# Closing an attention head: scale the three v shares out of PSUM and sum in SBUF, in place of sum first and divide in SBUF

**Profile.** One profiled execution on the slowest core, in us unless ns is written; L12 is line 12 of the kernel. 1 busy time (PEld: TensorE's weight loads), 2 busy tenths in 40 slices (PEclk: granted clock), 3 DMA queues, 4 the chain that ended last, 5 costly groups with the idle time before them and its releaser, 6 DMA issues. The chain is left out here.

```text
span 2216.2 us, 41391 instructions
## 1 busy us (share of the span) xinstructions
PE 2060.4 (93%) x14952; PEld 1723.7 (78%) x14952; DVE 1590.0 (72%) x3464; ACT 1139.2 (51%) x2299; POOL 977.4 (44%) x1451
## 2 busy tenths in 40 slices
PE   6999967999999999879995999999999999999996
PEld 5777754776667676658884989889989998998895
DVE  6676746999999999837883566666666666666665
ACT  4434332666666666646663444444444544444443
POOL 3555532999999999978770000000000000000001
PEclk9999985999999999979996999999999999999999
DMA  6555457545454445138876011111111112111101
GB/s 208 182 180 183 152 183 165 137 110 136 111 135 113 134 113 150 48 122 301 310 268 184 1 58 53 58 58 53 53 58 58 34 39 58 53 58 58 53 20 34
DMA packets 145404, 248.26 MB, mean 112 GB/s; under 512 B 18224, under 2 KB 70512, under 8 KB 145072
## 3 DMA queue, kind: packets, MB, share of 16 engines
q1 hardware_dynamic: 135984, 220.45, 33.8%
q10 hardware_dynamic: 9216, 25.17, 2.9%
HBM read 146.31 MB, written 96.63 MB: 110 GB/s over the span
## 5 line engine op out<-in xcount | busy, mean ns | idle before, releaser
L645 POOL TENSOR_TENSOR b_p_lo<-b_prob 128x512 f16<-128x512 f32 (+3 forms) x736 | 594.2, 845 | 52.0 <-ACT b_prob L670 52.0
L670 ACT ACTIVATE b_prob<-b_ps_second 128x512 f32<-128x512 f32 (+3 forms) x768 | 376.0, 490 | 181.6 <-PE b_ps_second L787 154.0
L1493 ACT ACTIVATE k_raw<-e_ps_h,e_b_sb 128x256 f32<-128x256 f32 x512 | 240.7, 470 | 423.8 <-PE e_ps_h L1622 423.7
L1610 PEld LDWEIGHTS e_ps_h<-k_w,f_w 128*128 128x128 f32 x3072 | 403.4, 189 | 36.0 <-issue 12.0
L1610 PE MATMUL e_ps_h<-k_w,f_w 128*128 128x256 f32 x3072 | 409.8, 283 | 12.2 <-DMA e_z_lo<-zm_tiles 11.6
L1643 PE MATMUL e_ps_y<-f_w,e_h_hi 128*128 128x512 f32 x1024 | 362.8, 395 | 0.0
L787 PE MATMUL b_ps_second<-b_qT,b_kT 128*128 128x512 f32 (+3 forms) x768 | 327.3, 427 | 8.3 <-DMA b_qT<-b_stage 8.0
L1543 DVE TENSOR_TENSOR k_raw<-k_raw,k_x_in 128x256 f32<-128x256 f32 x256 | 107.9, 421 | 307.7 <-ACT k_raw L1493 307.7
L94 POOL TENSOR_TENSOR e_coef<-e_mean_var,k_norm_consts 128x1 f32<-128x1 f32 x32 | 8.7, 272 | 719.0 <-DVE e_mean_var L1580 719.0
L1502 ACT ACTIVATE e_h_hi<-k_raw 128x256 fp32r<-128x256 f32 (+1 forms) x512 | 266.4, 520 | 84.9 <-DVE k_raw L1545 84.9
L801 PEld LDWEIGHTS b_ps_ctx<-b_v,b_prob 128*128 128x128 bf16 x2304 | 183.5, 98 | 155.4 <-POOL b_p_lo L645 62.5
(11 more groups left out here) (152 smaller groups left out, 3572.9 us busy)
## 6 DMA issues: line engine op xcount, KB each, us to landing
qk_cols<-a_qk_sb SPq DMA_DIRECT2D x128, 256.0 KB
b_qT<-qk_cols SPq DMA_DIRECT2D x192, 128.0 KB, 3.1
b_kT<-qk_cols SPq DMA_DIRECT2D x192, 128.0 KB, 3.5
xnT_tiles<-c_xnT ACTq DMA_DIRECT2D x32, 512.0 KB, 4.2
k_w<-xnT_tiles SPq DMA_DIRECT2D x16, 1024.0 KB, 5.2
v_rows<-a_v_sb SPq DMA_DIRECT2D x32, 388.0 KB, 5.8
b_v<-v_rows SPq DMA_DIRECT2D x16, 776.0 KB, 4.8
a_x_sb<-x SPq DMA_DIRECT2D x16, 512.0 KB, 5.7
```

What stands on the lines that cost most here:

```text
L645: nc.gpsimd.tensor_tensor(p_lo[:, r, :w], prob[:, r, :w], high_half(r)[:, :w], ALU.subtract).then_inc(lo_by_pool, 1)
L670: nc.scalar.activation(prob[:, n % RP, :w], ps_second[:, n % SB, :w], ACT.Exp, scale=SCALE).then_inc(exp_ready, 1)
L1493: nc.scalar.activation(h[:, f % 2, k], ps_h[:, bank(t, f), 0:G], ACT.Gelu_apprx_tanh, bias=b1_sb[:, f:f + 1]).then_inc((h0_ready, h1_ready ...
L1610: nc.tensor.matmul(ps_h[:, b, 0:G], wts.w1[:, w_, c, cols], xT[:, u, :, x_, c], start=first, stop=False, skip_group_check=True)
```

**Timings so far.**

| quantity | before |
|---|---|
| time, median of 3 runs | 2217.09 us |
| time of the profiled execution | 2218.14 us |
| its span | 2216.2 us |
| heads are closed, by the profile | from 380.3 to 968 us |
| TensorE busy, whole span | 2060.4 us (93%) |
| VectorE busy, whole span | 1590.0 us (72%) |
| ScalarE busy, whole span | 1139.2 us (51%) |
| GpSimd busy, whole span | 977.4 us (44%) |
| L645, GpSimd, the low halves, 736 times | 594.2 us, 845 ns each |
| L721, VectorE, the reciprocal of a head, 128 times | 21.6 us, 168 ns each |

**Task.**

```python
x = x + layernorm(attn(layernorm(x)))      # the change acts in here
x = x + layernorm(ffn(layernorm(x)))       # experts with low-rank parts, top 2 of 8
# attn:
scores = jnp.einsum('bhqd,bhkd->bhqk', q, k) * SCALE
scores = jnp.where(tok_mask, scores, -inf)           # causal, by blocks
attn = softmax(scores, axis=-1)
ctx = jnp.einsum('bhqk,bhkd->bhqd', attn, v)
return ctx.reshape(B, T, C) @ w_o.T
```

**Change tried.** The sum of the three shares and the scaling change places. Before, a reduction reads 384 columns of PSUM into `parts` (128 columns), the reciprocal follows, and a product of `parts` and the reciprocal, both in SBUF, gives the context. After, the reciprocal comes first, then a product of all 384 columns in PSUM with the reciprocal gives `scaled` in SBUF, and a reduction of `scaled` gives the context. The wait for the last chunk moves to the reciprocal, and TensorE's wait ahead of taking an accumulator again moves from the reciprocal to the product. The three steps still stand in three successive chunk steps.

```diff
-        parts = s.sb("parts", [P, 2, GT, D])
+        scaled = s.sb("scaled", [P, 2, GT, 3 * D])
...
-            def add_parts(m):
+            def invert(m):
                 acc = ps_ctx[:, m % 2, 0:GT * VW].rearrange("p (t w) -> p t w", w=VW)
                 dve.wait_ge(pv_done, last_chunk(m) + 1)
-                nc.vector.tensor_reduce(parts[:, m % 2], acc[:, :, 1:VW].rearrange("p t (a d) -> p t d a", d=D), AX_X,
-                                        ALU.add).then_inc(parts_ready, 1)
-
-            def invert(m):
+                nc.vector.reciprocal(recip[:, m % 2], acc[:, :, 0]).then_inc(recip_ready, 1)
+
+            def divide(m):
                 acc = ps_ctx[:, m % 2, 0:GT * VW].rearrange("p (t w) -> p t w", w=VW)
-                nc.vector.reciprocal(recip[:, m % 2], acc[:, :, 0]).then_inc(recip_ready, 1)
-
-            def divide(m):
+                dve.wait_ge(recip_ready, m + 1)
+                nc.vector.tensor_tensor(scaled[:, m % 2], acc[:, :, 1:VW], recip[:, m % 2].unsqueeze(2).broadcast_to([P, GT, 3 * D]),
+                                        ALU.mult).then_inc(scaled_ready, 1)
+
+            def add_parts(m):
                 i, g, h = m // 8, m // 4 % 2, m % 4
-                dve.wait_ge(parts_ready, m + 1)
-                dve.wait_ge(recip_ready, m + 1)
+                dve.wait_ge(scaled_ready, m + 1)
                 if h == 0 and i >= 2:
                     dve.wait_ge(ctx_stored[NG * (i % 2) + g], 16 * (i // 2))
-                nc.vector.tensor_tensor(ctx_sb[:, i % 2, GT * g:GT * (g + 1), h * D:(h + 1) * D], parts[:, m % 2],
-                                        recip[:, m % 2].unsqueeze(2).broadcast_to([P, GT, D]), ALU.mult).then_inc(ctx_ready, 1)
+                nc.vector.tensor_reduce(ctx_sb[:, i % 2, GT * g:GT * (g + 1), h * D:(h + 1) * D],
+                                        scaled[:, m % 2].rearrange("p t (a d) -> p t d a", d=D), AX_X, ALU.add).then_inc(ctx_ready, 1)
...
-                for back, step in enumerate((add_parts, invert, divide)):
+                for back, step in enumerate((invert, divide, add_parts)):
...
                 if kt == 0 and m >= 2:
-                    pe.wait_ge(recip_ready, m - 1)
+                    pe.wait_ge(scaled_ready, m - 1)
```

More of the change, by code:

```diff
@@ L548, in attention_phase @@
         pv_done = s.sem("pv_done")
-        parts_ready, recip_ready, ctx_ready = s.sem("parts_ready"), s.sem("recip_ready"), s.sem("ctx_ready")
+        recip_ready, scaled_ready, ctx_ready = s.sem("recip_ready"), s.sem("scaled_ready"), s.sem("ctx_ready")
         ctx_stored = s.sems("ctx_stored", 2 * NG)
@@ L711, in lo_part @@
                 nc.vector.tensor_tensor(p_lo[:, r], prob[:, r], high_half(r), ALU.subtract).then_inc(lo_by_dve, 1)
-            def add_parts(m):
+            def invert(m):
                 acc = ps_ctx[:, m % 2, 0:GT * VW].rearrange("p (t w) -> p t w", w=VW)
                 dve.wait_ge(pv_done, last_chunk(m) + 1)
-                nc.vector.tensor_reduce(parts[:, m % 2], acc[:, :, 1:VW].rearrange("p t (a d) -> p t d a", d=D), AX_X,
-                                        ALU.add).then_inc(parts_ready, 1)
-            def invert(m):
-                acc = ps_ctx[:, m % 2, 0:GT * VW].rearrange("p (t w) -> p t w", w=VW)
                 nc.vector.reciprocal(recip[:, m % 2], acc[:, :, 0]).then_inc(recip_ready, 1)
             def divide(m):
+                acc = ps_ctx[:, m % 2, 0:GT * VW].rearrange("p (t w) -> p t w", w=VW)
+                dve.wait_ge(recip_ready, m + 1)
+                nc.vector.tensor_tensor(scaled[:, m % 2], acc[:, :, 1:VW], recip[:, m % 2].unsqueeze(2).broadcast_to([P, GT, 3 * D]),
+                                        ALU.mult).then_inc(scaled_ready, 1)
+            def add_parts(m):
                 i, g, h = m // 8, m // 4 % 2, m % 4
-                dve.wait_ge(parts_ready, m + 1)
-                dve.wait_ge(recip_ready, m + 1)
+                dve.wait_ge(scaled_ready, m + 1)
                 if h == 0 and i >= 2:
                     dve.wait_ge(ctx_stored[NG * (i % 2) + g], 16 * (i // 2))
-                nc.vector.tensor_tensor(ctx_sb[:, i % 2, GT * g:GT * (g + 1), h * D:(h + 1) * D], parts[:, m % 2],
-                                        recip[:, m % 2].unsqueeze(2).broadcast_to([P, GT, D]), ALU.mult).then_inc(ctx_ready, 1)
+                nc.vector.tensor_reduce(ctx_sb[:, i % 2, GT * g:GT * (g + 1), h * D:(h + 1) * D],
+                                        scaled[:, m % 2].rearrange("p t (a d) -> p t d a", d=D), AX_X, ALU.add).then_inc(ctx_ready, 1)
             for c in range(NC):
```

**After the run.** The edit cost 2.6% of the run time.

The changed kernel takes 2274.73 us (median of 4 runs, 2273.09 to 2279.80) against 2217.34 us before (median of 4): 57.4 us slower, ratio 1.0263 (95% interval 1.0245 to 1.0281).

The account below looks back on a forecast made before the run. The prediction took GpSimd to bound attention; some 0.5 us an item, 8 us over 16 items, could go, and with VectorE taking part back it counted 6 us, giving 2211 us, range 2203 to 2219.

Parts of the forecast that it names:

- What bounds attention: In attention, GpSimd was taken as the limit, busy for all 100 us of a stretch, VectorE at 96.44, TensorE at 95.81.
- VectorE's work is nearly neutral: Closing of a head: 544 and 526 ns go, about 550 and 544 ns come; 0.02 us more per head, 0.2 an item.
- The old product delays GpSimd: SBUF-only products in attention lengthen GpSimd's chunks; removing eight an item frees some 0.5 us an item, 8 us over 16.
- That the relief becomes time: Of the 8 us freed on GpSimd in attention, VectorE, already at 96%, takes part back; 6 us counted as gain.
- The way to a slower kernel: Product out of PSUM waits for GpSimd, about 250 ns a head; costs about 12 us, 2229 in all; chance of slower 0.12.

**Why the prediction was wrong.**

**The main cause.** The changed kernel is 57.4 us slower (2274.73 against 2217.34 us) because a small operation of VectorE that the change doesn't touch, the copy of 16 columns in SBUF that begins the table of row shifts (L703), now takes 4.74 us instead of 0.18 us in 14 of 15 items (an item is four heads over 1024 rows). It waits until GpSimd, which works through a queue of chunks, has run dry; TensorE in turn waits for the table, and an item takes 41.0 us on average in place of 37.0. The products that the change took away, eight in an item, had been delaying GpSimd, and with such products in the stretch ahead of it the copy gets in. With four dummy products of the same size per item put back, results unused, the changed kernel took 2223.41 us, and the mean copy 609 ns in place of 2337; with four reductions in their place, an operation that does not wait for GpSimd, 2263.18 us and 2060 ns.

**What bounds attention: right before the change, not after it.** The forecast read GpSimd as the limit, busy for all 100 us of a stretch. That held. After the change GpSimd is busy 87 to 91 us of 100 and waits for ScalarE's exponentials, which wait for TensorE, which waits for the table.

**VectorE's work is nearly neutral: right, with one term a little off.** The product out of PSUM was estimated at 550 ns and took 545; the sum in SBUF was estimated at 544 and took 582. Per head 1297 ns (170 + 545 + 582) stand against 1238 before (544 + 168 + 526), 0.06 us more where 0.02 was counted. By itself this costs nothing that shows: with 16 of the 128 heads closed the new way the kernel took 2217.15 us, with half of them, and old products left in four well-spaced places of an item, 2215.51 us.

**The old product delays GpSimd: right, and the size came out near in part by luck.** The forecast said that some 8 us of GpSimd's work, 0.5 us an item, would go, and GpSimd's work did fall by 7.5 us, from 594.2 to 586.7. But the row from which it read that a product lengthens a chunk from 822 to 1271 ns lies across another operation, VectorE's own low half of 512 columns (L711). In the kernel before, VectorE's timeline:

```profile
949.86 0.52 DVE L729 TENSOR_TENSOR b_ctx_sb<-b_parts,b_recip 128x128 f32<-128x128 f32 x1
952.04 0.78 DVE L711 TENSOR_TENSOR b_p_lo<-b_prob 128x512 f16<-128x512 f32 x1 [1.67 <-ACT b_prob L670]
```

and GpSimd's chunks across each of the two (950.3 to 950.9 us, 952.4 to 953.4 us) in the groups by form:

```profile
L645 POOL TENSOR_TENSOR b_p_lo<-b_prob 128x512 f16<-128x512 f32 x1 | 1.1, 1087 | 0.0
...
L645 POOL TENSOR_TENSOR b_p_lo<-b_prob 128x384 f16<-128x384 f32 x1 | 1.3, 1271 | 0.0
```

The product costs its chunk 51 ns (1087, where the chunk just before took 1036), the low half 449 (1271 from 822). So it was wrong to share the price evenly over the fourteen operations of an item that wait for GpSimd, as if a product cost as much as a low half; and the chunks of 256 and 128 columns were left out of the sum.

**That the relief becomes time: this step failed.** The forecast turned the relief of GpSimd into 6 us of time. It left the six SBUF-only operations that stay in an item (those of VectorE with all operands in SBUF that at times wait for GpSimd) at their old waits; what a GpSimd that is held up less does to them it put at nothing, without a reason. The runs showed that one of them, the copy, waits for GpSimd to run dry, and GpSimd's idle time rose from 52.0 to 115.5 us: 63.5 us lost against 7.5 us won. Call a GpSimd operation undelayed if it follows the one before it without a gap and takes no more than 0.03 us over its undisturbed time. In the traces an SBUF-only operation that comes after 11 or fewer undelayed GpSimd operations always gets in soon, with fewer than three of them passing it (1,343 of 1,343); after 15 or more it nearly always stands until GpSimd is dry (81 of 90). Where the stall was kept away the gain shows, small: with half the heads closed the new way and old products left in four well-spaced places, an item took 36.83 us in place of 37.01 once the first items were over. In the kernel's time, 2215.51 us, a ratio of 0.9992 (0.9982 to 1.0002), it can't be told from nothing.

**The way to a slower kernel was the wrong one.** It had the product out of PSUM wait for GpSimd, 250 ns a head. It never waits: all 128 take 537 to 559 ns. The wait came to an operation that the forecast left out of its sum, since its line is not in the diff.

**It is not the copy's form, nor an arrival by chance at a bad moment.** With the copy made by an operation that doesn't wait for GpSimd, the next SBUF-only operation stood still for 4.52 us and the kernel took 2275.43 us. With the copy 0.2 us later it took 2272.95 us. Nor is it the number of new closings: three of eight, those whose products fell between the two writes of the table (it is written twice in an item), brought 2273.42 us, while four of eight in other places brought nothing.

**A page and the trace.** The Trainium skill ("SBUF — State Buffer", SBUF: two separate sides) says that the port pair shared by VectorE and GpSimd goes to whichever starts first "for the whole instruction". The traces agree for the kernel before, where no old product waited longer than one GpSimd operation. In the changed kernel the copy waited for six GpSimd operations in a row, 4.74 us, and with a tiny product of 4 columns added to it that product waited for eight, 5.40 us; so there one instruction of GpSimd is not the bound of the wait, and the measurement decides.

**What stays open.** Why GpSimd lets VectorE in early in a row of undelayed operations and not late in it was not found. The count of undelayed operations is a pattern read from the traces and borne out by three later runs, not a mechanism; two arrivals of the tiny product that looked the same to within 0.02 us had waits of 0.99 and 5.40 us. No run took the wait off both operations that write the table, so what the new closing is worth in all heads, without the stall and without dummy work, was not measured. Nor was the part of the loss that comes from TensorE's lower clock behind each stall (granted 0.50 where it was 1.00 ahead of it).

**What to carry to other kernels.**

Where VectorE and GpSimd share work in SBUF and GpSimd has a queue that never empties, an operation that contends with it is not only a cost: it may be what lets others in, as it was here. Before one is taken away, list the operations with all operands in SBUF that stay on VectorE and ask which engine waits for each of them; a copy of 16 columns that TensorE needs can cost more than the products saved. After such a change look for groups whose longest time is far above the median (175, 627 and 4752 ns here), on lines that the diff doesn't touch.

**What the runs showed of the hardware that was not expected.**

- An operation of VectorE with all operands in SBUF can be passed over by GpSimd again and again: six GpSimd operations went ahead of a copy that needs 0.18 us, and the copy ended 0.03 us after the last of them. The longest such wait was that of a low half of 512 columns, 11.83 us in the changed kernel with the tiny product added.
- Work that computes nothing made a kernel faster: 60 products with unused results, 34.4 us of VectorE's time in attention, took 51 us off the changed kernel (2274.73 to 2223.41 us).
- A product of 384 columns with one operand in PSUM (545 ns on average) costs VectorE hardly more beside a busy GpSimd than the SBUF-only product of 128 columns (526 ns), and it varies by 22 ns where the other ranged from 281 to 1048 ns.
